# A macaron block on eight cores: the first stage works tile by tile, with its loads asked for one by one

### What is the reference?

```python
def _L0_ffn_ref(x, Ws1, Ws2, W1, W2, Wr):
    out_shared = _sq_relu(xf @ Ws1) @ Ws2
    logits = xf @ Wr
    top_vals, top_idx = jax.lax.top_k(logits, TOP_K)
    rw = softmax(top_vals)
    prob = jnp.trunc(one-hot sum of rw)
    out_routed = prob-weighted sum over 8 experts of _sq_relu(xf @ W1[e]) @ W2[e]
    return out_shared + out_routed
...
x = x + 0.5 * _L0_ffn_ref(_layernorm(x), ...)
x = x + _L0_attn_ref(_layernorm(x), ...)
x = x + 0.5 * _L0_ffn_ref(_layernorm(x), ...)
```

### Which lines change?

The upward product now handles one tile a step: 32 matmuls of 128 columns into one bank instead of 8 of 512. Its lag falls from 6 to 3 steps, that of the downward product from 11 to 5, of the second rows from 12 to 6, of the second turn from 14 to 8 and of V from 17 to 10, so the stage has 26 steps instead of 33. T1's turns go through the one bank 1, the upward product through bank 0. The first eight V steps hold one half each, the last eight two. Loads: two x tiles at the opening, Ws1 in two halves beside them, x2 and x3 behind the halves of Ws1, the rest one by one as norms finish. The distance table is asked for in steps 6 to 9; its exponential moves from step 16 to step 12, its scalars from step 16 to step 8, and the routing test from step 28 to step 22.

```diff
 def v_no(j, hh):
 
-    return 2 * j + hh if j < LATE else j + LATE
-
-
-T1, UP, DOWN, ROW2, T2, VAL = 2, 6, 11, 12, 14, 17
+    if hh:
+        return LATE + 2 * j + 1
+    return j if j < LATE else 2 * j - LATE
+
+
+def v_halves():
+
+    out = [(j, 0) for j in range(LATE)]
+    for j in range(LATE, 16):
+        out += [(j, 0), (j - LATE, 1)]
+    return out
+
+
+T1, UP, DOWN, ROW2, T2, VAL = 2, 3, 5, 6, 8, 10
+TAB, TABLE, ROUTE = 8, 12, 22
...
-    def hs1(self, b, fc):
-        o = 2048 * (b % 2) + 512 * fc
-        return self.AT[:, o:o + 512]
+    def hs1(self, i):
+
+        return self.AT[:, 512 * (i % 8):512 * (i % 8) + 512]
...
             i = k - T1
-            ps = K.bank(6 + i % 2).bitcast(BF16)
+            ps = K.bank(1).bitcast(BF16)
             stage = K.stag[F.stage[("x", i)][0]]
             w.wait_ge(S.apply, F.appl[("x", i)])
             w.wait_ge(S.d_id, 16)
-            w.wait_ge(S.xn1, i - 1)
+            w.wait_ge(S.xn1, i)
...
         if on(UP):
-            j = k - UP
-            b, fc = j // 4, j % 4
-            w.wait_ge(S.d_ws1, 16)
-            w.wait_ge(S.relu, j - 1)
-            w.wait_ge(S.xn1, 4 * b + 4)
-            for dc in range(NDC):
-                m = te.matmul(K.bank(j % 2), K.ws1[:, dc, 128 * fc:128 * fc + 128], K.xnT1(dc, 512 * b, 512),
-                              start=dc == 0, stop=dc == 7, skip_group_check=True)
+            i = k - UP
+            w.wait_ge(S.relu, i)
+            w.wait_ge(S.xn1, i + 1)
+            for fc in range(4):
+                for dc in range(NDC):
+                    w.wait_ge(S.d_ws1, 16 if dc < 4 else 32)
+                    m = te.matmul(K.bank(0)[:, 128 * fc:128 * fc + 128], K.ws1[:, dc, 128 * fc:128 * fc + 128],
+                                  K.xnT1(dc, 128 * i, 128), start=dc == 0, stop=dc == 7, skip_group_check=True)
             m.then_inc(S.up, 1)
-            if fc == 3:
-                w.wait_ge(S.d_wr, 16)
-                w.wait_ge(S.lt, b)
-                for tt in range(4):
-                    for dc in range(NDC):
-                        m = te.matmul(K.bank(2)[:, 8 * tt:8 * tt + 8], K.xnT1(dc, 128 * (4 * b + tt), 128),
-                                      wr[:, dc, :], start=dc == 0, stop=dc == 7, skip_group_check=True)
-                m.then_inc(S.logit, 1)
         if on(VAL):
             v_half(k - VAL, 0)
         if on(DOWN):
             i = k - DOWN
-            b, tt = i // 4, i % 4
             w.wait_ge(S.d_ws2, 16)
-            w.wait_ge(S.square, 4 * b + 4)
+            w.wait_ge(S.square, i + 1)
             for dh in range(2):
                 w.wait_ge(S.add, 2 * i + dh - 1)
                 for fc in range(4):
-                    m = te.matmul(K.bank(3 + dh), K.hs1(b, fc)[:, 128 * tt:128 * tt + 128],
+                    m = te.matmul(K.bank(3 + dh), K.hs1(i)[:, 128 * fc:128 * fc + 128],
                                   K.ws2[:, fc, 512 * dh:512 * dh + 512], start=fc == 0, stop=fc == 3,
                                   skip_group_check=True)
                 m.then_inc(S.down, 1)
-        if on(VAL) and k - VAL < LATE:
-            v_half(k - VAL, 1)
+        if on(VAL) and k - VAL >= LATE:
+            v_half(k - VAL - LATE, 1)
+        if on(UP):
+            i = k - UP
+            lo = 8 * (i % 4)
+            w.wait_ge(S.d_wr, 16)
+            w.wait_ge(S.lt, i // 4)
+            for dc in range(NDC):
+                m = te.matmul(K.bank(2)[:, lo:lo + 8], K.xnT1(dc, 128 * i, 128), wr[:, dc, :], start=dc == 0,
+                              stop=dc == 7, skip_group_check=True)
+            m.then_inc(S.logit, 1)
...
+        if on(UP + 1) and (k - UP) % 4 == 0:
+            i = k - UP - 1
+            b = i // 4
+            w.wait_ge(S.logit, i + 1)
+            ve.tensor_copy(K.LT[:, 32 * b:32 * b + 32], K.bank(2)[:, 0:32]).then_inc(S.lt, 1)
...
-            j = k - UP - 1
-            b, fc = j // 4, j % 4
-            w.wait_ge(S.relu, j + 1)
-            ve.tensor_mul(K.hs1(b, fc), K.hs1(b, fc), K.hs1(b, fc)).then_inc(S.square, 1)
-            if fc == 3:
-                w.wait_ge(S.logit, b + 1)
-                ve.tensor_copy(K.LT[:, 32 * b:32 * b + 32], K.bank(2)[:, 0:32]).then_inc(S.lt, 1)
+            i = k - UP - 1
+            w.wait_ge(S.relu, i + 1)
+            ve.tensor_mul(K.hs1(i), K.hs1(i), K.hs1(i)).then_inc(S.square, 1)
...
-        if k == 16:
+        if k == TAB:
...
-        if k == ROW2 + 16:
+        if k == ROUTE:
...
     for k in range(16 + VAL):
         on = lambda lag: 0 <= k - lag < 16
         if on(UP + 1):
-            j = k - UP - 1
-            b, fc = j // 4, j % 4
-            w.wait_ge(S.up, j + 1)
-            w.wait_ge(S.down, 8 * (b - 1))
-            sc.activation(K.hs1(b, fc), K.bank(j % 2), AF.Relu).then_inc(S.relu, 1)
+            i = k - UP - 1
+            w.wait_ge(S.up, i + 1)
+            w.wait_ge(S.down, 2 * (i - 7))
+            sc.activation(K.hs1(i), K.bank(0), AF.Relu).then_inc(S.relu, 1)
...
+        if k == TABLE:
...
+def x_load(K, S, sp, i):
+    sp.dma_start(K.xs[i], K.x0_d[128 * i:128 * i + 128, :]).then_inc(S.d_x[i], 16)
+
+
 def sync_open(K, S, sp):
-    for i in range(4):
-        sp.dma_start(K.xs[i], K.x0_d[128 * i:128 * i + 128, :]).then_inc(S.d_x[i], 16)
+    x_load(K, S, sp, 0)
+    x_load(K, S, sp, 1)
     sp.dma_start(K.ac, K.ds_d.broadcast_to([128, 1])).then_inc(S.d_cols, 16)
     sp.dma_start(K.cols, K.cols_d).then_inc(S.d_cols, 16)
-    for i in range(4, 16):
-        sp.dma_start(K.xs[i], K.x0_d[128 * i:128 * i + 128, :]).then_inc(S.d_x[i], 16)
-    for j in range(8):
-        sp.dma_start(K.wide[:, 496 * j:496 * j + 496], K.widea_d[:, 496 * j:496 * j + 496]).then_inc(S.d_wide, 16)
-    sp.dma_start(K.XT[0:1, :], K.rows_d[1:2, :]).then_inc(S.d_ra, 16)
-    sp.dma_start(K.GC[0:1, 0:D], K.rows_d[3:4, :]).then_inc(S.d_ra, 16)
 
 
 def sync_first(K, F, S, sp, w):
+    for i, v in ((2, 16), (3, 32)):
+        w.wait_ge(S.d_ws1, v)
+        x_load(K, S, sp, i)
+    x_load(K, S, sp, 4)
...
+        if 1 <= k < 12:
+            w.wait_ge(S.apply, F.appl[("x", k - 1)])
+            x_load(K, S, sp, k + 4)
+        if k == 5:
+            sp.dma_start(K.XT[0:1, :], K.rows_d[1:2, :]).then_inc(S.d_ra, 16)
+            sp.dma_start(K.GC[0:1, 0:D], K.rows_d[3:4, :]).then_inc(S.d_ra, 16)
+        if k in (6, 7, 8, 9):
+            for j in (2 * k - 12, 2 * k - 11):
+                sp.dma_start(K.wide[:, 496 * j:496 * j + 496], K.widea_d[:, 496 * j:496 * j + 496]
+                             ).then_inc(S.d_wide, 16)
...
-    po.dma_start(K.ws1, K.Ws1_d.rearrange("(c p) f -> p c f", p=128)).then_inc(S.d_ws1, 16)
+    for c in (0, 4):
+        if c:
+            po.wait_ge(S.d_ws1, 16)
+        po.dma_start(K.ws1[:, c:c + 4, :], K.Ws1_d[128 * c:128 * c + 512, :].rearrange("(c p) f -> p c f", p=128)
+                     ).then_inc(S.d_ws1, 16)
 
 
 def pool_first(K, F, S, po, w):
-    w.wait_ge(S.d_x[3], 16)
     po.dma_start(K.ws2, K.Ws2_d.rearrange("(c p) f -> p c f", p=128)).then_inc(S.d_ws2, 16)
     po.dma_start(K.sel[:, :], K.sel_d).then_inc(S.d_sel, 16)
-    w.wait_ge(S.d_x[7], 16)
     for k in range(2):
+        w.wait_ge(S.d_x[4 + k], 16)
...
-        if k == ROW2 + 12:
+        if k == ROW2 + 11:
...
-        if k == ROW2 + 16:
+        if k == ROW2 + 14:
```

More of the change, by code:

```diff
@@ L1017, in v_half @@
         n = v_no(j, hh)
[L1018 to L1021, removed]
+        w.wait_ge(S.v_out, n - 1)
         wt = as8(K.slot(hh))
@@ L1132, in tensor_general @@
         w.wait_ge(G.tr, NT)
[L1133 to L1141, removed]
+        for n, (j, hh) in enumerate(v_halves()):
+            w.wait_ge(G.v_out, n - 1)
+            wt = as8(K.slot(hh))
+            for dc in range(NDC):
+                m = te.matmul(K.bank(6 + n % 2), K.xnT2(dc, 128 * j, 128), wt[:, dc, :], start=dc == 0,
+                              stop=dc == 7, skip_group_check=True)
+            m.then_inc(G.v_mm, 1)
 def bank_ready(S, P, w, key):
@@ L1470, in vector_first @@
             ve.tensor_copy(K.KT[:, :].rearrange("p (c t) -> p c t", c=8)[:, :, 128 * i:128 * i + 128],
-                           K.bank(6 + i % 2).bitcast(BF16).rearrange("p (c t) -> p c t", c=8)).then_inc(S.xn1, 1)
+                           K.bank(1).bitcast(BF16).rearrange("p (c t) -> p c t", c=8)).then_inc(S.xn1, 1)
         if on(T2):
@@ L1855, in scalar_first @@
             v_out(k - VAL, 0)
-        if on(VAL) and k - VAL < LATE:
-            v_out(k - VAL, 1)
-        if k == 16:
+        if on(VAL) and k - VAL >= LATE:
+            v_out(k - VAL - LATE, 1)
+        if k == TABLE:
             w.wait_ge(S.tab, 3)
@@ L1896, in scalar_general @@
         w.wait_ge(G.v_ones, 1)
[L1897 to L1902, removed]
+        for n, (j, hh) in enumerate(v_halves()):
+            w.wait_ge(G.v_mm, n + 1)
+            sc.activation(K.v_dst(j, hh), K.v_src(6 + n % 2), AF.Identity, bias=0.0, scale=1.0
+                          ).then_inc(G.v_out, 1)
```

(11 more changed lines are left out.)

### What did one profiled run look like?

One profiled execution on the slowest core, in us unless ns is written; L12 is line 12 of the kernel. 1 busy time (PEld: TensorE's weight loads), 2 busy tenths in 40 slices (PEclk: granted clock), 3 DMA queues, 4 the chain that ended last, 5 costly groups with the idle time before them and its releaser, 6 DMA issues.

```text
span 1250.5 us, 26951 instructions; the slowest of 8 cores (1230.1 to 1250.5 us)
## 1 busy us (share of the span) xinstructions
PE 1157.8 (93%) x10196; PEld 587.9 (47%) x10196; DVE 816.3 (65%) x1190; ACT 722.6 (58%) x758; POOL 28.4 (2%) x66
## 2 busy tenths in 40 slices
PE   1899999999989899999899999999999988899997
PEld 1445444444334654444365444446444434755445
DVE  5785635655557965658896555899656688624285
ACT  4664557676674766664586666468667643422332
POOL 1000000000000000000000000000000000000000
PEclk9999999999998999999999999999999998999999
DMA  9951699999999542334733242572223178955504
GB/s 214 243 171 68 148 122 115 112 158 115 142 140 213 132 140 72 107 110 136 217 101 140 72 131 86 163 226 99 106 82 127 68 225 265 322 183 185 186 2 169
DMA packets 67759, 181.71 MB, mean 145 GB/s; under 512 B 5150, under 2 KB 43044, under 8 KB 57512
## 3 DMA queue, kind: packets, MB, share of 16 engines
q1 hardware_dynamic: 39208, 150.47, 37.2%
q0 software_dynamic: 28416, 29.41, 20.5%
HBM read 178.86 MB, written 51.38 MB: 184 GB/s over the span
## 4 chain that ended last, share of the span: by engine, by line
PE 72%; DMA 9%; DVE 8%; issue 5%; ACT 4%; SPq 0%; DVEq 0%; ACTq 0%; POOL 0%; POOLq 0%
PE PS L1280 15%; PE PS L1296 14%; PE PS L1182 10%; PE PS L1204 9%; PE PS L1224 9%; PE PS L1260 4%; PE PS L1024 3%; DMA VV<-Ws 2%; DMA Y<-x1sp 2%; PE PS L1057 2%; PE PS L1078 2%; DMA RG<-wcWo 1%; DVE EB L1602 1%; DMA KT<-wcWo 1%; ACT VV L1920 1%
## 5 line engine op out<-in xcount | busy, mean ns | idle before, releaser
L1920 ACT ACTIVATE VV<-PS 128x2048 bf16<-128x2048 f32 x128 | 240.3, 1877 | 125.2 <-PE PS L1182 124.2
L1920 ACT ACTIVATE EB<-PS 128x2048 bf16<-128x2048 f32 x128 | 240.3, 1877 | 115.7 <-PE PS L1182 114.1
L1296 PE MATMUL PS<-RG,H 128*128 128x512 bf16 x1024 | 248.0, 380 | 0.2 <-DMA RG<-wcW 0.2
L1280 PE MATMUL PS<-HT,RG 128*128 128x512 bf16 (+1 forms) x1216 | 235.4, 330 | 1.4 <-DVE H L1659 0.7
L1602 DVE TENSOR_TENSOR VV<-VV,DP 128x2048 bf16<-128x2048 bf16 x128 | 156.3, 1222 | 98.0 <-ACT VV L1920 97.7
L1602 DVE TENSOR_TENSOR EB<-EB,DP 128x2048 bf16<-128x2048 bf16 x128 | 156.3, 1221 | 42.8 <-ACT EB L1920 42.3
L1182 PE MATMUL PS<-QP,KT 64*128 64x512 bf16 x1024 | 156.9, 384 | 9.5 <-ACT VV L1920 5.0
L1280 PEld LDWEIGHTS PS<-HT,RG 128*128 128x128 bf16 x1216 | 105.8, 98 | 91.6 <-issue 38.8
L1296 PEld LDWEIGHTS PS<-RG,H 128*128 128x128 bf16 x1024 | 89.1, 98 | 115.2 <-issue 31.2
L1204 PEld LDWEIGHTS PS<-VV,EB 128*128 128x128 bf16 x2048 | 78.1, 97 | 35.9 <-issue 15.8
L1204 PEld LDWEIGHTS PS<-VV 128*128 128x128 bf16 x2048 | 79.5, 98 | 32.0 <-issue 9.5
(11 more groups left out here) (194 smaller groups left out, 1213.7 us busy)
## 6 DMA issues: line engine op xcount, KB each, us to landing
RG<-wcW SPq DMA_DIRECT2D x61, 1024.0 KB, 6.0
wcW<-W1a POOLq DMA_DIRECT2D x8, 1024.0 KB, 23.4
wcW<-W2a POOLq DMA_DIRECT2D x8, 1024.0 KB, 21.7
RG<-wcWo SPq DMA_DIRECT2D x6, 1024.0 KB, 11.4
Y<-x1sp SPq DMA_DIRECT2D x12, 512.0 KB, 8.6
XT<-x1sp SPq DMA_DIRECT2D x12, 512.0 KB, 6.1
KT<-zsp SPq DMA_DIRECT2D x12, 512.0 KB, 7.5
out<-KT SPq DMA_DIRECT2D x12, 512.0 KB, 3.2
```

The costliest lines, as they stand in the source:

```text
L1280: m = te.matmul(K.bank(P.bank_of[key])[:, 0:nn], as8(K.slot(kk))[:, dc, 128 * fc:128 * fc + 128], K.HT[:, 512 * dc + lo:512 * dc + lo + nn ...
L1296: m = te.matmul(K.bank(P.bank_of[key]), K.H1[:, 512 * g + 128 * tt:512 * g + 128 * tt + 128], as8(K.slot(kk))[:, g % 8, :], start=g == 0, ...
L1920: sc.activation(K.eb(k), K.PS[:, 0:2048], AF.Exp, bias=-12.0, scale=1.0).then_inc(S.exp, 1)
```

### How long did it take before?

| what | value |
|---|---|
| spans of the eight cores | 1230.1 to 1250.5 us |
| TensorE busy in the whole span | 1157.8 us (93%) |
| VectorE, ScalarE busy | 816.3 us (65%), 722.6 us (58%) |
| TensorE busy, 0 to 30 us and 30 to 150 us | 5.05 us, 111.67 us |
| VectorE busy, 0 to 150 us | 102.02 us |
| ScalarE busy, 0 to 150 us | 84.18 us |
| mean DMA rate, 15 to 70 us | 222 to 281 GB/s by stretch, the 16 engines full |
| granted TensorE clock, 60 to 80 us; else in the first 150 us | 0.83; 1.00 |
| ScalarE's exponential over the distance table (L1861) | 3.7 us, once, in step 16 |
| ScalarE's normalizing of one tile (L1830) | 1.24 us, 32 times |

### Faster or slower?

Run time went up by 0.67%.

The changed kernel takes 1251.12 us in the median against 1243.65 us for the kernel before, measured together: a ratio of 1.0067, 95% interval [1.0047, 1.0087]. It is slower by some 8 us, where 8 us less were forecast.

What follows compares the result with a forecast made beforehand. The first stage was taken as bound by Ws1's landing, then VectorE, then TensorE: step 6 near 29 us, step 16 near 99, end near 149, 8 us earlier; attention moves forward whole, giving 1238 us, range 1230 to 1247.

Steps and rivals of the forecast that it cites:

- Ws1 lands at 17 to 19 us instead of 30: Start of the first stage: Ws1 in halves with a handshake, x2 among them, lands at 17 to 19 us, not 30.
- x6 lands near 31 us, step 6 begins near 29 us: First stage: x tiles share engines with Ws2 and Wv; x6 lands about 31 us, step 6 begins near 29 us.
- The earlier start is a gain: First stage: Ws1's earlier landing, though not won back whole, brings the stage's end near 149 us, 8 us earlier.
- Steps 6 to 15 take 70 us, scalars and exponential included, at VectorE's pace: Middle of the first stage: VectorE takes 6.7 us a step, 67 us in all; scalars and exponential add some 3 us.
- The last ten steps are TensorE's and take 50 us: Tail of the first stage, steps 16 to 25: TensorE's upward, downward and V products and turns take together 50 us.
- The strongest way to slower: steps stretched to 8 us by coupled engines: First stage: VectorE, ScalarE and TensorE wait for each other; at 8 us a step, stage end 162, kernel 1251 us; slower 0.10.

### Why was the prediction wrong?

The main cause of the slower kernel is that its loads land too late for the shorter lags (the number of steps by which an operation trails). VectorE now needs Ws1 in step 4 and Ws2 in step 6, where it was step 7 and step 12, and the x tiles are asked for one by one: by 60 us VectorE had waited 25.0 us for x tiles, against 10.3 us before. By 50 us VectorE had done 19.8 us of work, against 29.2 us in the kernel before; the next 50 us gave back 2.2 us of that, and TensorE, nearly gapless over the last 50 us of the stage in both kernels, closed it at 164.4 us instead of 156.9. The kernel took 1.0067 times as long.

How much is due to the weights was measured: with the loads of Ws1 and Ws2 cut to an eighth and a quarter in both orders of steps, the difference between the orders shrank from 0.67% to about 0.2% in the time, and from 7.5 to 3.9 us in the stage's end (from 6.9 to 2.7 us in the means of the eight cores). So the weights' landing, their bytes together with the wait of x3 for the second half of Ws1, makes half of the loss or somewhat more. With the moved exponential in four pieces, the stretch from the first residual add to the end of the stage took 2.7 us less; the time (1.0041 instead of 1.0067) points the same way, but the two intervals overlap. The 3.9 us that are left with small weight loads are not taken apart: the exponential was in that kernel too, and so was an x2 that waited for Ws1 and came at 17.9 us.

Point by point:

- *Ws1 lands at 17 to 19 us instead of 30.* It landed at 22.2 us. The term was mis-sized: the sum priced bytes by engine time only, 9.2 us for all of Ws1, and the halves took 10.7 and 8.2 us with a handshake between them (the second is asked for only when the first is in), in which the DMA engines' busy share fell to 0.30 for 4 us.
- *x6 lands near 31 us, step 6 begins near 29 us.* This is the step that failed. x3 alone landed at 31.8 us: it was held back until all of Ws1 was in, and then took 9.5 us beside Ws2 (4.7 us when Ws2 was kept away). Step 6, which the first residual add opens, began at 42.7 us, 13.7 us late. Two terms are missing. The forecast let Ws2 share the engines with the x tiles but never added it up: by the very rates used, the six x tiles of steps 0 to 5, Ws1 and Ws2 are 9.7 + 9.2 + 9.2 = 28.1 us of engine time, behind a start at 2.8 us, so that the last of them is in at about 31 us (an estimate; Ws2 landed at 34.0 us). And it gave nothing to the work that stands between the last landing and step 6: behind x3 came a norm, a turn, two upward products, a relu and a downward product, 10.9 us in all. Ws2 itself was in 7.6 us before that downward product began, so its price in the change was the time it took from x3.
- *The earlier start is a gain.* The first upward product did start at 21.7 us, 8.6 us sooner than before, and the kernel was slower all the same. The forecast forgot what the long lags did: they let VectorE and ScalarE work off x tiles for twelve steps while Ws1 (30 us) and Ws2 (asked for at 14.0 us, landed 28.7 us later) were under way. With the new order and the loads of before, VectorE had done even less by 50 us (18.75 us), although the DMA engines were full. And with the old order and the new loads the kernel was 1.0163 times as slow, because it needs its x tiles early. Neither half of the change was faster alone, and together they aren't either.
- *Steps 6 to 15 take 70 us, scalars and exponential included, at VectorE's pace.* The time is right: 42.7 to 113.7 us, 71.0 us. The engine is right for less than half of it: from 69.8 us on the chain went mostly through TensorE, which the forecast had just below VectorE, with ScalarE's exponential as a hole of 3.4 us in it. The two engines were that close, so some of this agreement is luck.
- *The last ten steps are TensorE's and take 50 us.* Right: 113.7 to 164.4 us, 50.7 us, with the upward products at 1.79 us a tile.
- *The strongest way to slower: steps stretched to 8 us by coupled engines.* Right in direction, and in time by luck (1251 us named, 1251.12 measured), wrong in mechanism: the steps kept their forecast length, and the time went before them.

TensorE's clock doesn't set the two kernels apart at their start. In the changed kernel, after an idle stretch of TensorE from 25.7 to 34.6 us, the granted clock was 0.50 of full, the lower of its two levels, 1.2 GHz, and the next upward product took 3.43 us instead of 1.79. But the kernel before paid about the same at its first upward product, 3.47 us instead of 1.73, though the clock row stands at 1.00 there:

```profile
30.31 3.47 PE PS L1057 x8
```

The Trainium skill's "TensorE: Matmul & The Clock Gate", section "What's actually happening", has the array throttled by default and released by activity; the doubled first products of both kernels agree with it, and in the kernel after so do the rows, 0.50 behind the idle time and 1.00 again from 40 us.

What stays open: whether any order of loads makes the short lags win. Asking for x2 and x3 at once (1.0087) and holding Ws2 back (1.0137) did not. Why GpSimd asked for Ws2 only at 19.0 us, 4.3 us after it had issued the second half of Ws1, the profile doesn't show. Nor does the stage's end account for every time: with x2 and x3 at the opening it came 1.3 us sooner than in the change, at a ratio no lower, and with the old order and the new loads it came 12.9 us later than before, where the kernel took some 20 us more. Loads that need no cast, and the short lags with x2 and x3 free and the exponential split together, were not tried.

### What carries over to other kernels?

A lag between pipeline stages is also the time in which weights may land: before shortening it, list every load that the shorter steps need, sum their time on the shared DMA engines up to that step, add the dependent work behind the last landing, and compare busy time done by a fixed early moment, not the time of the first product. Do so on each engine that limits the stage: with the old order and the new loads VectorE had done 21.0 us by 50 us, more than the 19.8 us of the change, and the stage still ended 5.3 us later, as TensorE had done 14.2 us instead of 19.7. Where little slack follows, work not done in the waiting time comes back at the end, here 7.5 us of VectorE's 9.3. And a load behind the landing of another can leave the DMA engines idle in between, here at a share of 0.30 for 4 us.

### What did the runs show of the hardware?

The time of the casting loads (float32 in memory, bfloat16 on the core) depended on their company about as much as on their size: all of Ws2, 1 MB in bfloat16, took 15.0 us in the change, 17.9 us when asked for only behind x3, 25.9 us with the new order and the loads of before, and 28.7 us in the kernel before. Half of Ws1, half as many bytes, took 7.6 to 8.4 us as the second piece, and 14.0 us with x2 and x3 asked for at the opening and four further x tiles queued beside it.
